# New orders of work in layer one and plain turns in layer two of a two-layer graph kernel

## What was changed

The lists of steps of TensorE, ScalarE, VectorE and GpSimd in layer one are put in a new order; the order of layer two's steps stays, but the second transposition of y (`y1`) now comes behind the first two products of layer two. TensorE keeps the highest value that it has waited for on each semaphore and leaves out a wait for a value that it has already passed. In layer two, `out` no longer multiplies each block by two made matrices (one that picks the row sums, one that shifts the columns and appends minus their sum); it transposes the block with the identity. VectorE now sums the 63 columns itself and writes the 64th column by an instruction of its own, and GpSimd no longer builds the two matrices. The lists of the other three engines are cut here.

```diff
 PE_ORDER = """
-    move0 stat0 strip0 gate0 strip1 move1 move2 strip2 gate1 move3 gate2 strip3 turn0.1 turn0.2 gate3 strip4 gate4
-    strip5 stat3 strip6 gate5 stat1 stat2 strip7 gate6 turn1.2 gate7 prod0.0 strip8 gate8 strip9 turn0.3 turn0.4
-    prod0.1 gate9 turn0.5 turn0.6 strip10 strip11 gate10 gate11 own2 prod1.0 turn1.3 turn1.4 prod1.1 strip12 gate12
-    strip13 gate13 turn1.5 turn1.6 strip14 gate14 strip15 gate15 turn0.7 turn1.8 strip16 strip17 gate16 turn1.7
-    gate17 own3 strip18 gate18 strip19 turn3.4 gate19 turn0.8 prod2.0 prod3.0 gate20 gate21 turn2.3 turn2.4 strip22
-    strip23 prod2.1 gate22 prod3.1 gate23 turn2.5 own4 strip24 gate24 strip25 gate25 turn2.6 turn2.8 prod5.1 gate26
-    prod4.1 gate27 turn3.5 turn3.6 prod4.0 prod5.0 strip28 gate28 strip29 gate29 turn2.7 turn3.7 prod6.1 gate30
-    gate31 own5 prod7.1 strip32 strip33 turn4.5 prod6.0 gate32 gate33 turn5.6 turn4.6 prod7.0 gate34 own6 gate35
-    prod9.1 prod8.1 turn4.7 turn5.7 strip36 gate36 strip37 gate37 turn3.8 strip38 prod10.1 prod11.1 turn6.7 own7
-    gate38 strip39 gate39 prod8.0 turn4.8 turn5.8 prod9.0 turn6.8 turn7.8 prod11.0 own8 prod12.0 prod13.0 prod10.0
-    prod12.1 prod14.0 prod15.0 prod14.1 y0 prod15.1 prod13.1 y1 layer0.0 layer1.0 layer2.0 layer3.0 layer0.1
-    layer1.1 layer4.0 layer5.0 layer6.0 layer7.0 layer8.0 layer9.0 layer10.0 layer11.0 layer2.1 layer12.0 layer13.0
-    layer14.0 layer15.0 layer3.1 layer4.1 layer5.1 layer6.1 layer7.1 layer8.1 layer9.1 layer10.1 out0 layer11.1
-    layer12.1 layer13.1 layer14.1 layer15.1 layer0.2 layer1.2 layer2.2 out1 layer3.2 layer4.2 layer5.2 layer6.2
-    layer7.2 layer8.2 layer9.2 layer10.2 layer11.2 layer12.2 layer13.2 layer14.2 layer15.2 out2
+    move2 move0 strip0 move3 move1 stat0 gate0 gate1 strip1 gate2 strip2 strip3 strip4 gate3 stat1 strip5 gate4
+    strip6 gate5 gate6 turn1.2 strip7 gate7 prod0.1 turn0.1 stat2 gate8 turn0.8 strip8 gate9 stat3 strip9
+    prod0.0 turn0.5 turn0.7 prod1.1 turn0.2 strip10 turn1.7 strip11 gate10 gate11 turn1.6 turn1.8 prod1.0 gate12
+    own2 strip12 gate13 turn0.4 strip13 turn0.6 strip14 turn1.4 strip15 gate14 gate15 gate16 strip16 turn0.3
+    turn1.3 strip17 gate17 turn1.5 prod3.1 prod2.1 strip18 gate18 strip19 gate19 turn2.8 turn3.4 prod3.0 turn2.7
+    gate20 prod2.0 own3 gate21 strip22 turn2.3 gate22 turn2.5 strip23 gate23 turn2.4 strip24 gate24 own4 gate25
+    strip25 prod4.1 prod5.1 gate26 turn3.8 gate27 prod5.0 prod4.0 turn3.7 turn2.6 gate28 strip28 gate29 strip29
+    turn3.6 turn3.5 prod6.1 prod7.1 own5 turn4.5 gate30 gate31 turn4.8 strip32 turn4.6 prod7.0 prod6.0 gate32
+    strip33 gate33 turn5.6 turn4.7 gate34 gate35 own6 prod8.1 prod8.0 prod9.1 turn5.7 gate36 gate37 strip36
+    strip37 turn5.8 prod10.1 prod11.1 own7 turn6.7 strip38 gate38 turn7.8 prod11.0 strip39 own8 turn6.8 gate39
+    prod9.0 prod13.0 prod10.0 prod12.0 prod15.0 prod14.0 prod13.1 y0 prod14.1 prod12.1 prod15.1 layer0.0
+    layer1.0 y1 layer2.0 layer3.0 layer0.1 layer1.1 layer4.0 layer5.0 layer6.0 layer7.0 layer8.0 layer9.0
+    layer10.0 layer11.0 layer2.1 layer12.0 layer13.0 layer14.0 layer15.0 layer3.1 layer4.1 layer5.1 layer6.1
+    layer7.1 layer8.1 layer9.1 layer10.1 out0 layer11.1 layer12.1 layer13.1 layer14.1 layer15.1 layer0.2
+    layer1.2 layer2.2 out1 layer3.2 layer4.2 layer5.2 layer6.2 layer7.2 layer8.2 layer9.2 layer10.2 layer11.2
+    layer12.2 layer13.2 layer14.2 layer15.2 out2
 """
...
 def ln2_steps(piece):
 
     _, q0, q1 = piece
-    return 5 + 2 * 2 * (q1 - q0)
+    return 7 + 2 * 2 * (q1 - q0)
...
+        passed = {}
+
+        def pe_wait(pe, semaphore, value):
+
+            if passed.get(semaphore.name, 0) < value:
+                passed[semaphore.name] = value
+                pe.wait_ge(semaphore, value)
+
         def pe_split(pe, n, part, k):
 
-            pe.wait_ge(ident_made, 3)
+            pe_wait(pe, ident_made, 3)
             u_part = next(i for i, (first, end) in enumerate(U_PARTS) if first <= k * G < end)
             if part == "move":
-                pe.wait_ge(u_split, (u_part + 1) * SPLIT_STEPS)
+                pe_wait(pe, u_split, (u_part + 1) * SPLIT_STEPS)
             else:
-                pe.wait_ge(u_stacked, (u_part + 1) * len(STACKS))
+                pe_wait(pe, u_stacked, (u_part + 1) * len(STACKS))
...
             pair, q0, q1 = PIECES[n]
-            pe.wait_ge(turn_made, TURN_STEPS)
-            pe.wait_ge(y2_out, n + 1)
+            pe_wait(pe, y2_out, n + 1)
             for q in range(q0, q1):
-                pe.matmul(sums_bank[n][:, 2 * (q - q0):2 * (q - q0 + 1)], y2_sb[:, pair, q * P:(q + 1) * P],
-                          turn_sums[:, :], start=True, stop=True)
-                t = pe.matmul(yn2_bank[n][:, (q - q0) * P:(q - q0 + 1) * P], y2_sb[:, pair, q * P:(q + 1) * P],
-                              turn_last[:, :], start=True, stop=True)
+                t = pe.transpose(yn2_bank[n][:, (q - q0) * P:(q - q0 + 1) * P], y2_sb[:, pair, q * P:(q + 1) * P],
+                                 ident[:, :])
             t.then_inc(yn2_ready, 1)
...
             v.wait_ge(yn2_ready, n + 1)
-            v.reciprocal(of_piece(rden, piece), sums_bank[n][:, 0:end - first]).then_inc(ln2_step, 1)
+            products = yn[:, :, 1:C]
+            v.reciprocal(of_piece(rden, piece), yn[:, :, 0]).then_inc(ln2_step, 1)
+            v.tensor_reduce(of_piece(last, piece), products, AX.X, ALU.add, negate=True).then_inc(ln2_step, 1)
             v.wait_ge(ln2_step, done + 1)
-            v.tensor_tensor(t, yn, spread(of_piece(rden, piece)), ALU.mult).then_inc(ln2_step, 1)
-
+            v.tensor_tensor(t[:, :, 0:C - 1], products,
+                            of_piece(rden, piece).unsqueeze(2).to_broadcast([P, end - first, C - 1]), ALU.mult).then_inc(ln2_step, 1)
             v.wait_ge(ln2_step, done + 2)
+            v.tensor_tensor(t[:, :, C - 1], of_piece(last, piece), of_piece(rden, piece), ALU.mult).then_inc(ln2_step, 1)
+
+            v.wait_ge(ln2_step, done + 4)
             v.scalar_tensor_tensor(out=sq, in0=t, scalar=0.0, in1=of_piece(x1, piece), op0=ALU.max,
                                    op1=ALU.add).then_inc(ln2_step, 1)
-            v.wait_ge(ln2_step, done + 3)
+            v.wait_ge(ln2_step, done + 5)
             v.scalar_tensor_tensor(out=t, in0=t, scalar=0.0, in1=sq, op0=ALU.min, op1=ALU.add).then_inc(ln2_step, 1)
...
-        def pool_turn(g):
-
-            last = turn_last[:, :].rearrange("p (h c) -> p h c", h=2)
-            g.memset(turn_last[:, :], 0.0).then_inc(turn_made, 1)
...
             g.wait_ge(const_made, 3)
-            pool_turn(g)
             for kind, what in POOL_STEPS:
```

More of the change, by code:

```diff
@@ L211 @@
+    layer1.0 y1 layer2.0 layer3.0 layer0.1 layer1.1 layer4.0 layer5.0 layer6.0 layer7.0 layer8.0 layer9.0
[3 more added lines that the diff above has]
+    layer12.2 layer13.2 layer14.2 layer15.2 out2
 """
 ACT_ORDER = """
-    move0 stat0 gate0 move1 move2 gate1 move3 gate2 stack1 gate3 gate4 turn0.1 turn0.2 stat3 gate5 stat1 stat2 gate6
@@ L214 @@
[L214 to L218, removed]
@@ L219 @@
-    out1 out2
+    move2 move0 move3 move1 stat0 gate0 gate1 gate2 stack1 gate3 stat1 gate4 gate5 gate6 turn1.2 gate7 turn0.1
+    stat2 gate8 turn0.8 gate9 stat3 turn0.5 turn0.7 turn0.2 turn1.7 gate10 gate11 turn1.6 turn1.8 gate12 own2
+    gate13 turn0.4 turn0.6 turn1.4 gate14 gate15 gate16 turn0.3 turn1.3 gate17 turn1.5 gate18 gate19 turn2.8
+    turn3.4 turn2.7 gate20 own3 gate21 turn2.3 gate22 turn2.5 gate23 turn2.4 gate24 own4 gate25 gate26 turn3.8
+    gate27 turn3.7 turn2.6 gate28 gate29 turn3.6 turn3.5 own5 turn4.5 gate30 gate31 turn4.8 turn4.6 gate32
@@ L220 @@
+    gate33 turn5.6 turn4.7 gate34 gate35 own6 turn5.7 gate36 gate37 turn5.8 own7 turn6.7 gate38 turn7.8 own8
+    turn6.8 gate39 y0 y1 out0 out1 out2
 """
 DVE_ORDER = """
-    strip0 k0 strip1 strip2 k1 strip3 k2 strip4 strip5 k3 k4 degree0 strip6 k5 strip7 k6 strip8 k7 strip9 degree1 k8
-    k9 strip10 strip11 k10 k11 strip12 strip13 k12 k13 strip14 strip15 k14 k15 strip16 degree2 k16 strip17 k17
-    strip18 strip19 k18 k19 strip20 strip21 k20 k21 strip22 degree3 k22 strip23 k23 strip24 strip25 k24 k25 strip26
@@ L225 @@
[L225 to L228, removed]
+    strip0 k0 strip1 k1 strip2 k2 strip3 strip4 k3 degree0 strip5 k4 strip6 k5 k6 strip7 k7 degree1 strip8 k8
+    strip9 k9 strip10 strip11 k10 k11 strip12 k12 strip13 k13 strip14 strip15 k14 k15 degree2 strip16 k16
@@ new lines @@
+    strip17 k17 strip18 strip19 k18 k19 strip20 strip21 k20 k21 strip22 degree3 strip23 k22 k23 strip24 k24
+    strip25 k25 strip26 k26 strip27 k27 degree4 strip28 strip29 k28 k29 strip30 strip31 strip32 k30 k31 degree5
+    strip33 k32 k33 strip34 strip35 k34 k35 degree6 strip36 k36 strip37 k37 strip38 degree7 k38 strip39 k39
+    degree8 center0 center1 scale0 center2 scale1 center3 scale2 center4 scale3 center5 scale4 center6 scale5
+    center7 scale6 scale7 norm0 norm1 last0 norm2 last1 last2
@@ L229 @@
 """
 POOL_ORDER = """
```

(67 more changed lines are left out.)

## What the kernel has to compute

```python
# x: (8, 2048, 64), adj: (8, 2048, 2048), U: (2048, 16), all float32
def layer0(x, W, U, w_scale):
    Ws = 0.5 * (W + swapaxes(W, -1, -2))
    K = Ws * sigmoid(U @ U.T)[None]
    d = rsqrt(maximum(K.sum(-1), 1e-12))
    K = K * d[:, :, None] * d[:, None, :]
    return w_scale * einsum('bnm,bmc->bnc', K, x)

def layer1(x, adj):
    A = adj + eye(N)
    out = einsum('bij,bjd->bid', A, x) / sum(A, axis=2, keepdims=True)
    return where(isnan(out), 0, out)

x = layernorm(x + layer0(x, adj, U, w_scale))
x = layernorm(x + layer1(x, adj))
```

## The kernel as it stood

| what | before |
|---|---|
| time, median of 3 runs | 130.38 us (130.2 to 131.56) |
| profiled execution: its own time | 130.23 us |
| profiled execution: span of the slowest core | 128.5 us |
| spans of the 8 cores | 125.8 to 128.5 us |
| TensorE matmul, busy | 110.3 us (86%) |
| VectorE, busy | 74.3 us (58%) |
| ScalarE, busy | 56.2 us (44%) |
| GpSimd, busy | 30.5 us (24%) |

### Its profile

How to read it: one execution, slowest core, us unless ns; L and a number is a source line. 1 busy time by engine, 2 the same in 40 slices (tenths; PEclk the granted TensorE clock), 3 DMA queues, 4 the chain that set the end, 5 groups by cost and what they waited for, 6 DMA issues and landing times.

```text
span 128.5 us, 2268 instructions; the slowest of 8 cores (125.8 to 128.5 us)
## 1 busy us (share of the span) xinstructions
PE 110.3 (86%) x672; PEld 58.9 (46%) x672; DVE 74.3 (58%) x275; ACT 56.2 (44%) x217; POOL 30.5 (24%) x71
## 2 busy tenths in 40 slices
PE   5855479998748999999999899997999999999820
PEld 4643265555626257345437354332333334657710
DVE  2956457785975477759639630009998000077992
ACT  4528658787953497759595578011000001001000
POOL 6010013410040015045242530503544000004151
PEclk9999959999997699999999999999999999999995
DMA  3999999999999999999964000000000000000022
GB/s 99 158 314 228 318 360 317 328 316 300 323 299 305 343 321 293 346 311 310 314 207 159 3 0 0 5 0 0 0 0 3 5 0 0 0 0 0 5 82 82
DMA packets 10268, 20.73 MB, mean 161 GB/s; under 512 B 1040, under 2 KB 3856, under 8 KB 10256
## 3 DMA queue, kind: packets, MB, share of 16 engines
q1 hardware_dynamic: 10256, 20.58, 51.3%
HBM read 20.05 MB, written 0.52 MB: 160 GB/s over the span
## 4 chain that ended last, share of the span: by engine, by line
PE 44%; SPq 21%; DMA 19%; issue 5%; DVE 4%; POOL 2%; ACT 1%; POOLq 1%; DVEq 0%
PE acc L556 19%; SPq L897 17%; DMA k_sb<-in_w 13%; PE acc L511 12%; DMA v_sb<-in_v 6%; SPq L903 4%; PE kt L534 3%; PE wt L493 2%; PE wt L569 2%; PE gate L503 2%; POOL rstd L868 1%; DVE k_sb L720 1%; PE gate L567 1%; PE wt L542 1%; ACT k_sb L627 1%
## 5 line engine op out<-in xcount | busy, mean ns | idle before, releaser
L511 PE MATMUL acc<-k_sb,z_sb 128*64 128x512 f32 x128 | 33.0, 623 | 0.5 <-POOL z_sb L830 0.5
L720 DVE SCALAR_TENSOR_TENSOR k_sb<-k_sb,gate 128x512 f32<-128x512 f32 (+3 forms) x40 | 23.3, 604 | 6.0 <-ACT gate L601 5.0
L601 ACT ACTIVATE gate<-gate 128x512 f32<-128x512 f32 (+3 forms) x40 | 20.0, 522 | 14.3 <-PE gate L503 13.9
L627 ACT ACTIVATE k_sb<-kt 128x256 f32<-128x256 f32 (+1 forms) x71 | 23.3, 346 | 6.6 <-PE kt L534 6.5
L712 DVE TENSOR_TENSOR k_sb<-v_sb,wt 128x512 f32<-128x512 f32 (+3 forms) x32 | 18.4, 586 | 12.5 <-PE wt L493 12.3
L556 PE MATMUL acc<-v_sb,u_both 128*64 128x512 f32 (+1 forms) x128 | 24.5, 541 | 0.0
L493 PE MATMUL wt<-ident,v_sb 128*128 128x128 f32 x104 | 17.6, 291 | 7.7 <-DMA v_sb<-in_v 7.7
L493 PEld LDWEIGHTS wt<-ident,v_sb 128*128 128x128 f32 x104 | 12.3, 146 | 14.1 <-DMA v_sb<-in_v 12.7
L534 PE MATMUL kt<-ident,k_sb 128*128 128x128 f32 x113 | 16.9, 283 | 0.0
L534 PEld LDWEIGHTS kt<-ident,k_sb 128*128 128x128 f32 x113 | 13.2, 144 | 5.3 <-issue 1.8
L556 PEld LDWEIGHTS acc<-v_sb,u_both 128*64 128x64 f32 x128 | 9.0, 137 | 14.5 <-issue 12.8
(11 more groups left out here) (72 smaller groups left out, 98.2 us busy)
## 6 DMA issues: line engine op xcount, KB each, us to landing
v_sb<-in_v SPq DMA_DIRECT2D x21, 512.0 KB, 13.8
v_sb<-in_v SPq DMA_DIRECT2D x20, 256.0 KB, 7.7
k_sb<-in_w SPq DMA_DIRECT2D x4, 512.0 KB, 16.1
k_sb<-in_x SPq DMA_DIRECT2D x1, 512.0 KB, 4.8
z_sb<-in_x SPq DMA_DIRECT2D x1, 384.0 KB, 8.2
v_sb<-in_v SPq DMA_DIRECT2D x2, 128.0 KB, 6.3
out_x<-k_sb SPq DMA_DIRECT2D x1, 256.0 KB, 2.1
v_sb<-in_v SPq DMA_DIRECT2D x1, 192.0 KB, 6.5
```

Source lines behind the costliest of these rows:

```text
L511: mm = pe.matmul(acc[C * h:C * (h + 1), pair, :], z_sb[:, place(m), :], k_row(m, 2 * pair + h), start=(m == 0), stop=True, skip_group_chec ...
L601: act.activation(ap, ap, ACT.Sigmoid).then_inc(gate_ready, 1)
L627: act.activation(dst, src, ACT.Copy, accum_out=row_parts[:, place(q), turned_slot(g):turned_slot(g) + 1]).then_inc(kt_kept, 1)
L720: v.scalar_tensor_tensor(out=dst, in0=dst, scalar=0.5, in1=gate[:, s % 2, 0:strip_width(m, c)], op0=ALU.mult, op1=ALU.mult, accum_out=row_ ...
```

## Timing with the edit

The kernel now needs 3.0% less time.

| | before | after |
|---|---|---|
| time, median | 130.38 us | 126.56 us (126.05 to 127.51, 4 runs) |
| after to before | | 0.970, 95% interval 0.961 to 0.978 |
| profiled execution: its own time, span of the slowest core | 130.23, 128.5 us | 127.51, 125.8 us |
| mean span of the 8 cores | 127.3 us | 124.4 us |

A forecast was written before the change was run, and what follows sets the result against it. TensorE was taken to set layer one's pace once the loads allow it. 130.4 us less 1.6 (layer one) and 0.5 (second y turn), with layer two about nothing, gave 128.3 us, range 126.6 to 130.0.

The forecast's parts named there:

- VectorE's new instructions in layer two: Layer two: a reduction and a small instruction per piece, about 0.6 + 0.2 us, some 2.2 us in all on VectorE.
- layer two, forecast at nothing: Layer two: 1.4 us won on TensorE + 0.76 us VectorE idle time - 2.2 us new instructions is about nothing.
- TensorE's part in layer two: Layer two: plain transposes (0.17 us) replace 0.31 + 0.33 us a block; four blocks give about 1.4 us, three about 1.1.
- the products: Layer one, blocks 10 and 11: about 1.8 us less work left behind their wait for scaled x; 1.6 us taken.
- the second turn of y: Two products of layer two before the second y turn cover most of its 0.70 us wait: 0.5 us.
- TensorE's two waits just before strip 18: Layer one: two products (1.94 us) fill gaps of 1.18 and 1.19 us, moving about 2 us of work into idle time.

## Review

### Why it was faster than predicted

The kernel was forecast at 128.3 us and took 126.56 us, 3.8 us less than before and not 2.1.

**The step that failed: VectorE's new instructions in layer two.** They were forecast at 2.2 us (0.6 for a reduction and 0.2 for a small instruction in each of the three pieces, scaled by size), which with 0.76 us of idle time before the second piece cancelled the 1.4 us won on TensorE. They cost 0.97 us: the way from the reciprocal to the first addition grew from 0.97, 0.82 and 0.52 us to 1.46, 1.18 and 0.64 us. The forecast took them at full length, and a little too long: their records add up to 1.87 us. The rest of the miss is overlap, as instructions of VectorE that don't wait for each other overlap here: the 0.63 us reduction begins inside the 0.25 us in which the next instruction had waited for the reciprocal, and the product behind it starts 0.09 us before its record ends. The Trainium skill says under "VectorE: DVE Perf Modes", section "The DRAIN you can't avoid", that the next operation does not start until the pipeline is empty, and that one that is not held, in the Trainium skill's sense of the word, starts earlier. The trace agrees with the latter, with a reduction that starts 0.13 us behind the start of a reciprocal of 0.21 us. So layer two, forecast at nothing, gave 1.27 us; with its transposes and reductions alone in the old orders the kernel was faster by 0.9% (ratio 0.991, 0.988 to 0.993), 1.2 us.

**TensorE's part in layer two came out as forecast, but not from the lengths named.** 1.4 us were forecast before VectorE's first reciprocal; the way from the first instruction of the turn to that reciprocal fell from 2.09 to 0.69 us, 1.40 us. The forecast named 0.31 + 0.33 us for a block before and 0.17 us for a transpose, and four such blocks would give 1.9 us. Only the first block took 0.31 + 0.33 us; the three behind it took 0.12 + 0.33 us each.

**Layer one: the size was near, the reason half wrong.** 1.6 us were forecast for the products and 0.5 for the second turn of y. The orders alone, with the old layer two, were faster by 2.0% (ratio 0.980, 0.975 to 0.985), 2.6 us, and the trace gives 2.21 us, the same on all cores. The main cause is that fewer things stand behind a point that the orders hardly move. The products of blocks 10 and 11 need an x whose scale hangs on a late transfer, the mirrored rows of these blocks: in the kernel before, it was ready 4.69 to 5.08 us after VectorE's wait for that transfer, on all cores. In the mean of the cores it was ready at 70.1 to 70.8 us in six kernels that ran on chips of about the same speed, and TensorE began the products 0.1 to 0.7 us behind it in all of them. From there to the first turn of y it took 14.33 us before and 11.39 us after, of which 0.93 us is a product that now comes later: 2.0 us, where the forecast had 1.8 and took 1.6. The forecast also had it that the work is moved into TensorE's two waits just before strip 18. That is not where the room came from, or at most a small part of it: with the two products (of blocks 3 and 2) taken out of that gap again the changed kernel still took 126.70 us (ratio 0.974, 0.970 to 0.977), and with the gap filled by idle transposes the kernel before stayed at 129.92 us against 130.04 us. The room came from the order from strip 18 on as a whole. With that part alone new (the two products in the gap included) and the old layer two, the ratio was 0.981; with only the part before strip 18 new, and the old one from there on but for one product and two turns moved ahead of the products of blocks 10 and 11, it was 0.996. In that last kernel the moved work still stood behind strips 36 and 37, whose loads are issued behind those of all earlier strips; TensorE waited 1.65 us for loads behind 40 us, and began these products 1.67 us behind their x. With the new late part it waited 0.21 us and began them 0.19 us behind. Which of the late part's moves gives how much was not separated.

**The second turn of y gave less.** 0.5 us were forecast for moving two products of layer two ahead of it. It gave 0.23 us: the 0.70 us wait for the copy of y went, and the products wait 0.47 us for their normalised x.

**The clock was no cause that the runs resolve.** TensorE's granted clock fell to the lower of its two levels behind the waits before 40 us on three cores before (0.57, 0.62 and 0.73 as means of the stretch from 40 to 44 us), and not after. With the waits filled by idle transposes it stayed at 1.00 on all cores and the time did not change (ratio 0.997 to 1.003): TensorE waited longer for the scaled x, 0.5 us in the mean of the cores against 0.2.

The waits that TensorE leaves out were not tried alone. The kernel that kept all of them, with the new order from strip 18 on only, had the ratio 0.981 (0.974 to 0.987) and the one without them, with all new orders, 0.980 (0.975 to 0.985), both with the old layer two; so they show no part of their own.

### What to carry to other kernels

Find the point that the last transfer sets, and count what stands behind it on the engine that works last: here, 2.0 us of work moved from behind it to before it came back in full (the new orders alone won 2.6 us, between 2.0 and 3.2), while filling a gap earlier bought only a longer wait at that point. The engine also needs room ahead of that point: with the same 2.0 us moved in the old order, where they stood behind the loads of the last strips, it came to the point 1.85 us late and the ratio was 0.995. And price a new instruction of VectorE by the step from its start to the next start in a chain like it, not by its length in the record, where it needs no result of the one before.

### What was not expected of the hardware

- With 17 transposes of the identity put into 2.4 us of waits the granted clock of the next 4 us was 1.00 where it had been 0.57 on the same core; TensorE was busy 3.65 us of the 4 us before and not 1.63. It was 1.00 on all 8 cores then, and on five without them.
- A product costs less next to another one: alone among other work the next instruction started 1.01 us after it (twice in the kernel that had the new order before strip 18 only), in a pair 0.93 us each, in a run of three 0.91. The new order has more pairs, and all products together kept TensorE busy 31.0 us, against 32.1 us in the old one, on the cores whose clock stayed up.
